# Graph attention with a mixture of experts: stores reordered, score rows from the projection, expert weights split in the first attention

### What is the reference?

```python
x: (3327, 256)   adj: (3327, 3327)   4 heads of 64   8 experts, 256 -> 1024 -> 256, top 2
def gnn(X):                                  # X = layernorm(x)
    Xw = einsum('hnd,hde->hne', Xh, W)
    f1 = einsum('hnd,hd->hn', Xw, V[:, 0, :, 0])
    f2 = einsum('hnd,hd->hn', Xw, V[:, 1, :, 0])
    att = masked_softmax(adj * sigmoid(f1[:, :, None] + f2[:, None, :]), adj != 0)
    Xn  = batchnorm(att @ Xw)
    emb = batchnorm(elu(Xn @ Wm.T + bm) + Xn)
    Y   = elu((att @ emb_heads) @ W^T)
    return batchnorm(elu(Y @ Wd.T + bd) + Y)
def ffn(xt):                                 # xt = layernorm(x)
    probs = softmax(xt @ Wg + bg); top 2 of 8, weights renormalised
    h = relu(xt @ W1[e] + b1[e]); y = h @ W2[e] + b2[e]
    return sum of the two chosen y, weighted
x = x + gnn(layernorm(x)); x = x + ffn(layernorm(x))
```

### Which lines change?

SyncE stores the kept scores from the first step on, and puts the four stores of the projected rows between steps 5 and 11 of pass 0 instead of ahead of all kept stores. The f1 score rows, which had 32 matmuls of their own, become two more columns per head pair of the projection (132 columns for 130); VectorE copies them out per tile, and one transpose gives the rows. In the first layer norm VectorE normalises three tiles of four and GpSimd one (half and half before), and ScalarE takes the second square root after four copies of f1b, not seven. The expert weights are split by VectorE alone, in 64 pieces of 128x512: one piece a step from step 26 to 65, two a step from 66 to 77. SyncE loads each raw piece (256 KB) and stores the split one in DRAM; the split weights are loaded whole where the f32 ones were. Splitting after the second attention, on ScalarE, VectorE and GpSimd, is gone. The core of the diff (steps are numbered over the four passes, T = 26):

```diff
 FIRST = 2
-W2_EARLY = 12
+PIECES = 2 * E * WG
+WRING = 3
...
 ident = sb("ident", [P, P])
-w_bd = sb("w_bd", [P, KT, P + 2])
+w_bd = sb("w_bd", [P, KT, P + 4])
 v_bd = sb("v_bd", [P, KT, 2 * H])
-wv = sb("wv", [P, KT, 2 * H])
...
 wvb = invb[:, 0:2 * P].rearrange("p (h c) -> p h c", h=2)
-f1row = raw[0:H, :, :].rearrange("p a n -> p (a n)")
+f1_tok = raw[:, 1, E * F * 3 // 2 - HALF:E * F * 3 // 2 - HALF + T * H]
+f1_rows = raw[0:T * H, 1, HALF - P:HALF]
...
-def w_piece(w_sb, k):
-    if w_sb is w1p:
-        return w1p[:, k + 1, :].bitcast(F32), w1p[:, k, 0:GRAN], w1p[:, k, GRAN:2 * GRAN]
-    g = E * WG - 1 - k
-    rows = w2p[:, g + 1, :].rearrange("p (t a f) -> p t a f", a=2, f=F)
-    return w2p[:, g, :].bitcast(F32).rearrange("p (t f) -> p t f", f=F), rows[:, :, 0, :], rows[:, :, 1, :]
+def w_source(n):
+    e, g = n // WG % E, n % WG
+    if n < E * WG:
+        k, f = g * GRAN // FF, g * GRAN % FF
+        return w1[e, k * P:(k + 1) * P, f:f + GRAN].rearrange("p (t f) -> p t f", f=F), w1_dram[e, :, g, :]
+    return w2[e, 2 * g * P:2 * (g + 1) * P, :].rearrange("(t p) f -> p t f", p=P), w2_dram[e, :, g, :]
+def pieces_at(g):
+    pieces = []
+    if T <= g < 3 * T - (PIECES - 2 * T):
+        pieces = [g - T]
+    elif 3 * T - (PIECES - 2 * T) <= g < 3 * T:
+        n = 2 * T - (PIECES - 2 * T) + 2 * (g - 3 * T + (PIECES - 2 * T))
+        pieces = [n, n + 1]
+    return pieces
+def w_halves(n):
+    raw_w = xc[:, 0, HALF + n % WRING * GRAN:HALF + (n % WRING + 1) * GRAN].rearrange("p (t f) -> p t f", f=F)
+    both_w = xc[:, 1, HALF + n % WRING * GRAN:HALF + (n % WRING + 1) * GRAN].bitcast(F16)
+    if n < E * WG:
+        parts = both_w.rearrange("p (a t f) -> p a t f", a=2, f=F)
+        return raw_w, both_w, parts[:, 0, :, :], parts[:, 1, :, :]
+    parts = both_w.rearrange("p (t a f) -> p t a f", a=2, f=F)
+    return raw_w, both_w, parts[:, :, 0, :], parts[:, :, 1, :]
...
             sp.dma_start(dst, src).then_inc(consts_loaded, 16)
-    sp.wait_ge(f1_copied, BLOCKS)
-    sp.dma_start(f1_dram, f1row).then_inc(f1_stored, 16)
+    sp.wait_ge(f1_copied, 1)
+    sp.dma_start(f1_dram.rearrange("h (t p) -> (h t) p", p=P), f1_rows).then_inc(f1_stored, 16)
...
-        dst = w1p[:, e * WG + 1:(e + 1) * WG + 1, :].rearrange("p g c -> p (g c)").bitcast(F32)
-        sp.dma_start(dst.rearrange("p (k f) -> p k f", k=KT), w1[e].rearrange("(k p) f -> p k f", p=P)).then_inc(w1_staged[e], 16)
+        sp.dma_start(w1p[:, e * WG:(e + 1) * WG, :], w1_dram[e]).then_inc(w1_loaded, 16)
...
+    def load_raw(n):
+        sp.dma_start(w_halves(n)[0], w_source(n)[0]).then_inc(w_raw[n % WRING], 16)
...
     ends = (0, T // 3, 2 * T // 3, T - 3, T)
-    for t0, t1 in zip(ends, ends[1:]):
-        sp.wait_ge(xw_copied, t1)
-        sp.dma_start(xw_dram.rearrange("(t p) f -> p t f", p=P)[:, t0:t1, :],
-                     xw_tm[:, t0:t1, :]).then_inc(xw_stored, 16)
-    sp.wait_ge(xw_stored, 64)
             keep(g)
+        if 4 <= g < 12 and g % 2:
+            t0, t1 = ends[g // 2 - 2:g // 2]
+            sp.dma_start(xw_dram.rearrange("(t p) f -> p t f", p=P)[:, t0:t1, :],
+                         xw_tm[:, t0:t1, :]).then_inc(xw_stored, 16)
+        if g + STAGES == T:
+            sp.wait_ge(xw_stored, 64)
             sp.dma_start(b2_dram[1:2, :], b2low).then_inc(b2_stored, 16)
+        for n in pieces_at(g):
+            sp.wait_ge(w_split, n + 1)
+            sp.dma_start(w_source(n)[1], w_halves(n)[1]).then_inc(w_kept[n % WRING], 16)
+            if n + WRING < PIECES:
+                load_raw(n + WRING)
+        if g == T - 2:
+            sp.wait_ge(stage_copied, T)
+            for n in range(WRING):
+                load_raw(n)
...
     sp.wait_ge(masked, STEPS + STEPS // 2)
+    for i in range(WRING):
+        sp.wait_ge(w_kept[i], 16 * len(range(i, PIECES, WRING)))
...
             sp.wait_ge(lg_done, 1)
-        dst = w2p[:, e * WG:(e + 1) * WG, :].rearrange("p g c -> p (g c)").bitcast(F32)
-        sp.dma_start(dst.rearrange("p (t f) -> p t f", t=FT), w2[e].rearrange("(t p) f -> p t f", p=P)).then_inc(w2_staged[e], 16)
+        sp.dma_start(w2p[:, e * WG + 1:(e + 1) * WG + 1, :], w2_dram[e]).then_inc(w2_loaded, 16)
...
-    def normalise_odd(half):
+    def normalise_some(half):
         for t in range(half * T // 2, (half + 1) * T // 2):
-            if t % 2:
+            if t % 4 == 3:
                 nc.gpsimd.tensor_scalar(xtm[:, t, :], xtm[:, t, :], mv[:, t, 0:1], rstd[:, t:t + 1],
-                                        ALU.subtract, ALU.mult).then_inc(odd_normed, 1)
+                                        ALU.subtract, ALU.mult).then_inc(some_normed, 1)
...
-    normalise_odd(0)
+    normalise_some(0)
     load_mask(1, 0, mask_loaded[1])
-    normalise_odd(1)
+    normalise_some(1)
...
-    for k in range(W2_EARLY, E * WG):
-        src, high, low = w_piece(w2p, k)
-        pool.wait_ge(w2_high, k + 1)
-        nc.gpsimd.tensor_tensor(low, src, high, ALU.subtract).then_inc(w2_low, 1)
...
         copy_transposed(t, tr_done, tr_copied, buf_e)
-    for i in range(2 * NB - 1):
+    for i in range(2 * NB):
+        if i == NB:
+            sqrt_half(1)
         copy_f1b(i)
-    sqrt_half(1)
-    copy_f1b(2 * NB - 1)
...
                 act.wait_ge(tr_copied_late, T // 2)
-            if g == SLOTS - 2:
-                act.wait_ge(f1_copied, BLOCKS)
...
     second_attention()
-    for k in range(WG):
-        w1_high_half(k)
-    pieces = WG
         elu_parts(UNITS + n, m, b, None if which == 1 else DMB)
-        if which == 2:
-            w1_high_half(pieces)
-            pieces += 1
         copy_transposed(t, tr2_done, tr2_copied, buf_e)
-    for k in range(E * WG - WG - UNITS):
-        w1_high_half(WG + UNITS + k)
-        if k < W2_EARLY:
-            w2_high_half(k, W_SCALE)
     nc.scalar.activation(gate[:, 1, :], gate[:, 0, :], ACT.Exp).then_inc(gate_exp, 1)
-    scale_w2(W2_EARLY)
-    for k in range(W2_EARLY, E * WG):
-        if k + 1 < E * WG:
-            scale_w2(k + 1)
-        act.wait_ge(w2_scaled, k + 1 - W2_EARLY)
-        w2_high_half(k, 1.0)
...
-    def normalise_even(half):
+    def normalise_most(half):
         for t in tiles:
-            if t % 2 == 0:
+            if t % 4 != 3:
                 nc.vector.tensor_scalar(xtm[:, t, :], xtm[:, t, :], mv[:, t, 0:1], rstd[:, t:t + 1],
-                                        ALU.subtract, ALU.mult).then_inc(even_normed, 1)
+                                        ALU.subtract, ALU.mult).then_inc(most_normed, 1)
...
     first_stats(0)
-    normalise_even(0)
+    normalise_most(0)
     nc.vector.tensor_copy(wvb, wv_ps[:, 0, 0:2].rearrange("p (h a) -> p h a", a=1).to_broadcast([P, 2, P])).then_inc(wv_copied, 1)
-    nc.vector.tensor_copy(wv[:, :, :], wv_ps).then_inc(wv_copied, 1)
     for k in range(KT):
-        nc.vector.tensor_copy(w_bd[:, k, P:P + 2], wv_ps[:, k, H + 2 * k:H + 2 * k + 2]).then_inc(wv_copied, 1)
+        nc.vector.tensor_copy(w_bd[:, k, P:P + 4].rearrange("p (a h) -> p a h", a=2),
+                              wv_ps[:, k, :].rearrange("p (a h) -> p a h", a=2)[:, :, 2 * k:2 * k + 2]).then_inc(wv_copied, 1)
     first_stats(1)
-    normalise_even(1)
+    normalise_most(1)
         dve.wait_ge(xw_done, t + 1)
-        xw_ps = ps[:, 4 + t % 3, 0:KT * (P + 2)].rearrange("p (k c) -> p k c", k=KT)
-        nc.vector.tensor_copy(xw_tm[:, t, :].rearrange("p (k c) -> p k c", k=KT), xw_ps[:, :, 0:P])
-        nc.vector.tensor_scalar(f2h[:, t * H:(t + 1) * H].rearrange("p (k c) -> p k c", k=KT), xw_ps[:, :, P:P + 2],
-                                0.5, None, ALU.mult).then_inc(xw_copied, 1)
+        xw_ps = ps[:, 4 + t % 3, 0:KT * (P + 4)].rearrange("p (k c) -> p k c", k=KT)
+        nc.vector.tensor_scalar(f2h[:, t * H:(t + 1) * H].rearrange("p (k c) -> p k c", k=KT), xw_ps[:, :, P + 2:P + 4],
+                                0.5, None, ALU.mult)
+        nc.vector.tensor_copy(f1_tok.rearrange("p (k h t) -> p k h t", k=KT, t=T)[:, :, :, t], xw_ps[:, :, P:P + 2])
+        nc.vector.tensor_copy(xw_tm[:, t, :].rearrange("p (k c) -> p k c", k=KT), xw_ps[:, :, 0:P]).then_inc(xw_copied, 1)
...
         copy_xw(t)
-    for b in range(BLOCKS):
-        dve.wait_ge(f1_done, b + 1)
-        nc.vector.tensor_copy(f1row[:, b * BLK:(b + 1) * BLK], ps[0:H, b % 4, 0:BLK]).then_inc(f1_copied, 1)
+    dve.wait_ge(f1_done, 1)
+    nc.vector.tensor_copy(f1_rows, ps[0:T * H, 0, 0:P]).then_inc(f1_copied, 1)
         nc.vector.scalar_tensor_tensor(b2low, b2row, W_SCALE, b2high, ALU.mult, ALU.subtract).then_inc(b2_split, 2)
+    def split_weights(n):
+        raw_w, _, high, low = w_halves(n)
+        dve.wait_ge(w_raw[n % WRING], 16 * (n // WRING + 1))
+        if n >= WRING:
+            dve.wait_ge(w_kept[n % WRING], 16 * (n // WRING))
+        nc.vector.tensor_scalar(high, raw_w, W_SCALE, None, ALU.mult).then_inc(w_high, 1)
+        dve.wait_ge(w_high, n + 1)
```

(56 more changed lines are left out.)

### What does the profiler show before the change?

The page is one execution under the profiler, slowest core; times in us unless marked ns, Lnnn a source line. Parts: engine busy times, 40 slices in busy tenths (PEclk is TensorE's granted clock), DMA queues, the critical chain, the costliest instruction groups (busy, mean ns, idle before and its releaser), DMA issues.

```text
span 1699.6 us, 23328 instructions
## 1 busy us (share of the span) xinstructions
PE 1454.4 (86%) x8017; PEld 839.4 (49%) x8018; DVE 1040.4 (61%) x1131; ACT 1178.5 (69%) x900; POOL 300.7 (18%) x276
## 2 busy tenths in 40 slices
PE   6959989998999999754999999976627999999996
PEld 4425445554555455333333333333626677777774
DVE  6726576767666776492565656579886454454543
ACT  4649999999999999446999999955541222222221
POOL 4121001110000100000000000000042455555543
PEclk9979999999999999876999999998658999999999
DMA  6994338996534486527889998870730222222221
GB/s 114 148 231 142 161 129 242 189 217 174 209 131 173 153 204 166 151 92 255 317 303 326 312 347 306 304 277 4 266 99 23 39 37 43 43 37 40 42 41 23
DMA packets 130274, 276.61 MB, mean 163 GB/s; under 512 B 64953, under 2 KB 110137, under 8 KB 116893
## 3 DMA queue, kind: packets, MB, share of 16 engines
q1 hardware_dynamic: 108098, 243.52, 40.1%
q0 software_dynamic: 21552, 31.96, 15.9%
q10 hardware_dynamic: 560, 0.27, 0.1%
HBM read 206.84 MB, written 110.35 MB: 187 GB/s over the span
## 4 chain that ended last, share of the span: by engine, by line
ACT 41%; PE 32%; DVE 11%; issue 7%; DMA 6%; SPq 2%; POOL 1%; DVEq 0%; POOLq 0%; ACTq 0%
ACT ring L647 21%; ACT ring L641 18%; PE ps L1428 10%; PE ps L1440 9%; PE ps L1286 5%; PE ps L1311 3%; DMA stage<-xw_scratch 2%; DMA xw_scratch<-xc 1%; PE ps L1380 1%; DVE ring L1007 1%; DVE bnst L978 1%; DVE ring L889 1%; POOL ring L521 1%; DMA w1p<-in_w 1%; DVE hb L1169 1%
## 5 line engine op out<-in xcount | busy, mean ns | idle before, releaser
L889 DVE TENSOR_TENSOR ring<-ring,mask 128x3328 f32<-128x3328 f32 x156 | 564.6, 3624 | 374.5 <-ACT ring L647 374.5
L1286 PE MATMUL ps<-ring,stage 128*128 128x416 f32 x1664 | 602.0, 523 | 47.0 <-DVE ring L889 46.9
L641 ACT ACTIVATE ring<-f1b,f2h 128x1664 f32<-128x1664 f32 x312 | 506.2, 1668 | 59.7 <-DMA e_scratch<-ring 33.1
L1286 PEld LDWEIGHTS ps<-ring,stage 128*128 128x128 f32 x1664 | 320.2, 194 | 328.8 <-issue 263.4
L647 ACT ACTIVATE ring<-ring 128x3328 f32<-128x3328 f32 x156 | 462.0, 2961 | 0.1
L1311 PE MATMUL ps<-ring,stage 128*64 128x416 f32 x1664 | 306.3, 522 | 37.9 <-DMA stage<-xw_scratch 29.2
L1440 PE MATMUL ps<-w2p,hp 128*128 x944 | 303.0, 326 | 0.8 <-DVE hp L1177 0.8
L1428 PE MATMUL ps<-xtp,w1p 128*128 128x128 f16 x2832 | 290.9, 221 | 10.2 <-DVE hb L1169 4.4
L1428 PEld LDWEIGHTS ps<-xtp,w1p 128*128 x2832 | 229.2, 98 | 78.4 <-issue 21.1
L1311 PEld LDWEIGHTS ps<-ring,stage 128*64 128x64 f32 x1664 | 121.6, 138 | 222.2 <-issue 183.2
L791 ACT ACTIVATE ysb<-ps,gate_of 128x256 f32<-128x256 f32 x59 | 28.0, 475 | 246.9 <-PE ps L1440 238.0
(11 more groups left out here) (161 smaller groups left out, 901.8 us busy)
## 6 DMA issues: line engine op xcount, KB each, us to landing
e_scratch<-ring SPq DMA_DIRECT2D x52, 1664.0 KB, 6.4
ring<-e_scratch SPq DMA_DIRECT2D x52, 1664.0 KB, 7.3
mask<-in_adj_t POOLq DMA_DIRECT2D x65, 208.0 KB, 7.4
f1b<-f_scratch SPq DMA_DIRECT2D x7, 1664.0 KB, 9.7
stage<-xw_scratch SPq DMA_DIRECT2D x182, 64.0 KB, 3.5
w1p<-in_w SPq DMA_DIRECT2D x8, 1024.0 KB, 14.3
w2p<-in_w SPq DMA_DIRECT2D x8, 1024.0 KB, 9.8
raw<-inv_scratch SPq DMA_DIRECT2D x8, 416.0 KB, 15.2
```

Of the source, the lines that this page charges most:

```text
L641: nc.scalar.activation(slot[:, h * HALF:(h + 1) * HALF], f1b[:, gp % 2, h, :], ACT.Tanh, bias=f2h[:, t * H + (gp % 2) * 2 + h:t * H + (gp ...
L889: nc.vector.tensor_tensor(slot.rearrange("p (h n) -> p h n", h=2), slot.rearrange("p (h n) -> p h n", h=2), mask[:, t:t + 1, :].to_broadca ...
L1286: mm = nc.tensor.matmul(ps[:, h * NB + b, 0:BLK], stage[:, s, h * D:h * D + P], first_slot(g)[:, h * HALF + b * BLK:h * HALF + (b + 1) * BLK],
```

### How fast was the old version?

| | |
|---|---|
| median of 3 runs | 1704.55 us (1700.81 to 1705.38) |
| the profiled execution: its time, its span | 1701.35 us, 1699.6 us |
| busy share of the span | TensorE 86%, ScalarE 69%, VectorE 61%, GpSimd 18% |
| mean granted TensorE clock | 0.935 of full speed |
| VectorE busy from 80 to 100 us; ScalarE in the same stretch | 0.00 us; 0.00 us |
| DMA engines' mean busy share: 60 to 80, 80 to 100, 100 to 120 us | 0.93, 1.07, 1.01 |
| ScalarE busy from 200 to 300 us; TensorE; VectorE | 100.00; 94.83; 65.12 us |
| mask multiply on VectorE (L889), 128x3328 | x156, mean 3624 ns |
| DMA engines' mean busy share and rate, 760 to 1000 us | 0.89, 305 GB/s |

### What was expected?

The prediction took the chain at start and decoder to run through waits, not the busiest engine. It summed 1704.5 - 15 (start) - 12 (decoder) - 9 (routing) + 3 (price) = 1671.5 us, forecasting 1672 us, between 1654 and 1688.

### Did it help?

Run time went down by 3.0%.

The changed kernel takes 1653.08 us (median of 4, 1645.82 to 1657.10) against 1704.96 us before (median of 4, 1700.81 to 1705.38): ratio 0.9696, 95% interval 0.9658 to 0.9735. The profiled execution took 1654.89 us, with a span of 1653.2 us. That is 46.4 us less than the profiled span before; the medians differ by 51.9 us (the profiled executions lie 3.6 us under the median before and 1.8 us over it after).

What follows compares the result with a forecast made beforehand.

Steps and rivals of the forecast that it cites:

- the start: Up to the end of pass 0: storing kept steps first and other changes gain up to 23 us, counted as 15 us.
- the decoder: ScalarE's 14.07 us wait for the weight load and VectorE's 16 low halves of 0.69 us go; counted as 12 us.
- the routing: VectorE operations take 1.14 us beside GpSimd's subtractions, 0.39 us alone; with 20 subtractions gone, 9 us gained.
- the price: Steps with split pieces: a piece adds about 1.1 us on VectorE, two reach about 5.9 us in twelve steps; 3 us lost.
- the bound of 23 us: Start: most that the store order, the f1 matmuls leaving the path and GpSimd's halved normalising could gain together.
- the deduction of 8 us: Start, 23 to 15 us: mask loads share DMA engines with kept stores; GpSimd copies projected rows only between mask loads.
- the new order of the stores: Start: storing kept steps first takes most of two waits (16.68 and 10.16 us) off; step 6 about 14 us earlier at most.
- the earlier first mask: Start: f1 matmuls (11.28 us) leave the path, VectorE copies give back about 4 us, GpSimd's 8.69 us of normalising halves.
- strongest way to the other side: Late raw loads or split stores hold VectorE 0.9 us in each of 52 steps, start gains nothing: about 1731 us; slower 0.04.

### Why was the prediction right about the direction and too small in the sum?

The forecast was 1672 us, between 1654 and 1688; measured were 1653.08 us against 1704.96 us before, just under that range: a gain of 51.9 us where 33 were forecast. Between the two profiled executions, from which the stages are read, the gain is 46.4 us. Its main cause is that three stages became shorter: the start, up to the end of pass 0, by 24.1 us, the decoder by 16.2 us, the routing by 14.1 us; the other stages became 8.0 us longer. The forecast named all three and the price, and sized all four too small: 15, 12 and 9 us, and 3 us for the price.

- **Start: counted 15 us, measured 24.1 us; the step that failed was the bound of 23 us and the deduction of 8 us from it.** The forecast gave the new order of the stores at most 14 us and the earlier first mask 11.6 us (11.28 - 4 + 8.69 / 2), which makes 25.6 us and not the 23 it wrote. What the record shows is read from VectorE's mask of step 5, which the waits for stores hold up: it begins at 111.45 us before, at 93.56 us in the changed kernel with the old order of the stores put back, and at 72.15 us in the changed kernel. So the order brought 21.4 us instead of 14, and the rest 17.9 us instead of 11.6: 39.3 us in all. From that mask to the end of pass 0 it took 125.0 us before and with the old order put back, but 140.3 us in the changed kernel, because TensorE stands 13.7 us before GpSimd's copies of projected rows, which sit between mask loads in one queue. That mechanism the forecast had right, but for it and the shared DMA engines together it took 8 us off where 15.2 us were lost. The two errors go opposite ways: 39.3 - 15.2 us against 23 - 8 us. With GpSimd's copies set one to every mask load pass 0 ended at 197.2 us, 39.3 us before the 236.5 us of the old kernel, so the 15.2 us are those copies'. With the start of the change alone and the weights split as before, the kernel took 1675.55 us against 1699.56 us (ratio 0.9861, 0.9824 to 0.9897), so the start is the largest part.
- **Where the start's bound went wrong.** The idle time that ended at 106.8 us was taken for step 6, but ScalarE makes the next step's tanh ahead of a step's exp, so it was the mask of step 5 that stood there, and TensorE stood 18.97 us before that step in the old kernel. A bound counted from step 6 would be about one TensorE step (5.8 us) short, most of the difference between 14 and 21.4 us. The parts ahead of the first mask were too small as well: the first mask came 16.3 us earlier, and GpSimd's second normalising ended 11.5 us earlier (27.7 against 39.2 us), not 4.3, since its beginning also moved forward, from 30.50 to 23.79 us. The f1 columns, the shares of the layer norm and the earlier square root changed together; no run parts them.
- **Masks and stores share the DMA engines.** The mask loads, which GpSimd issues, and the kept stores, which SyncE issues, filled the DMA engines from 60 to 120 us (mean busy share 1.03 to 1.07 after). The Trainium skill, "DMA: Bandwidth & Descriptors", section "Issuing engines are not separate DMA queues", says that transfers of every issuing engine run on the same 16 engines and interleave; the trace agrees, with a median mask landing of 7.6 us between 20 and 150 us after against 6.5 us before. But this sharing is not what held TensorE: with the copies set one to every mask load the share from 60 to 100 us was the same (1.03 and 1.07), the masks landed in 7.4 us, and TensorE's waits for copies were gone.
- **Decoder: counted 12 us, measured 16.2 us.** The forecast read some 42 us of own work in a stretch of 58 and took 4 us off the difference of 16; that deduction, with no row behind it, is the step that failed. That the stretch came to 42.8 us is in part luck: the nearest row before is ScalarE's busy time, 42.18 us with the splits in it, while after the change no engine is busy for more than 38.5 us of it. Putting back the wait for the weight load alone gave 50.5 us, so the wait is 7.7 us; the other 8.5 us are left for the splits, which no run put back alone. With both gone the granted clock of TensorE in the stretch rose from a mean of 0.91 to 1.00.
- **Routing: counted 9 us, measured 14.1 us.** The mechanism was right and the size was off: 20 subtractions at 1.14 - 0.39 = 0.75 us make 15 us, which was discounted to 9. Putting back 20 subtractions alone lengthened the routing from 47.2 to 58.5 us. The Trainium skill, "SBUF — State Buffer", section "Who interferes with whom", says that VectorE and GpSimd share a pair of SBUF ports by an exclusive lock: a VectorE operation with two inputs in SBUF, or a copy in a two-port mode, waits out a GpSimd operation that reads SBUF. The trace agrees: beside subtractions of 1.20 us a VectorE addition of 128x80 took 1.20 us instead of 0.23 us and a copy of 128x128 took 1.06 us instead of 0.23 us.
- **Price: counted 3 us, measured 5.5 us in passes 1 to 3, or 8.1 us beside the start alone.** The forecast feared VectorE's time in the twelve steps with two pieces (5.9 us against 6.0). That was not it: with the same splits but no raw loads passes 1 to 3 took 466.4 us, against 474.0 us with the loads and 465.9 us without splits. The price is the raw loads, which the forecast's strongest way to the other side had named; it came out at 8 us in all instead of 0.9 us in each of 52 steps. It also hangs on what stands ahead of it: with the copies set one to every mask load the same passes took 471.2 us, 2.7 us more than in the old kernel.

So the mechanisms were named rightly and the sizes were not: the start was bounded from the wrong step, and 6 and 4 us were taken off routing and decoder with no row behind them. Runs that put back or left out one part show the start, the order of its stores, GpSimd's copies, the decoder's wait, the routing and the raw loads; the decoder's splits and the parts ahead of the first mask are remainders.

### What carries over to other kernels?

Where a stage's length minus its engines' own work is in the rows, take that difference as the estimate of the gain and deduct from it only what a row shows; here 16 and 15 us stood in the rows, 12 and 9 us were counted, and 16.2 (in part by luck) and 14.1 us were measured. Before pricing a wait by the step it seems to hold up, count the order of issue on the engine that waits: an engine that works one step ahead stands a step later than the one it delays. When a queue mixes transfers paced by DMA with small copies that another engine needs (mask loads and stage copies on GpSimd), freeing the engines upstream moves the wait to those copies; one changed condition there was worth 15 us of pass 0.

### What did the runs show that was not expected?

Beside the start alone, passes 1 and 2 of the changed kernel took 6.6 and 7.4 us longer, and pass 3 then ran in 150.0 us instead of 155.9. Without the raw loads passes 1 and 2 took only 3.1 and 1.5 us longer, and pass 3 made up 4.1 us (151.8 us). The likely reason, not tested, is that ScalarE, which sets 6.0 us a step, was by then ahead by the slots of the ring, so that pass 3 went at TensorE's pace: 150.0 / 26 = 5.77 us a step, with TensorE busy for 145.5 of the 150.0 us (149.4 of 156.0 us before). So a loss in one pass is not the loss of the kernel where the ring lets another engine catch up.
